# Two attention prologues: matmul work spread between single items, and three low splits behind the first maxima

**Profiler page.** The page is one execution under the profiler, slowest core; times in us unless marked ns, Lnnn a source line. Parts: engine busy times, 40 slices in busy tenths (PEclk is TensorE's granted clock), DMA queues, the critical chain, the costliest instruction groups (busy, mean ns, idle before and its releaser), DMA issues.

```text
span 486.9 us, 6203 instructions; the slowest of 8 cores (481.3 to 486.9 us)
## 1 busy us (share of the span) xinstructions
PE 426.7 (88%) x2248; PEld 215.6 (44%) x2248; DVE 333.8 (69%) x533; ACT 269.6 (55%) x521; POOL 86.5 (18%) x159
## 2 busy tenths in 40 slices
PE   7698859799999999989978998999899999999982
PEld 3464623233333333333436776774366533333331
DVE  5578638698988888880115777774688688995443
ACT  2542337577777777779943243035310478777850
POOL 6233200000314040400123234134000000101111
PEclk9899969899999999999958899899999889999996
DMA  6116437593010110300020000000000000000000
GB/s 176 24 39 133 124 75 170 103 158 80 3 45 6 43 30 19 103 11 5 0 78 0 0 2 1 1 0 1 1 0 5 0 3 3 5 1 5 11 21 13
DMA packets 17023, 18.28 MB, mean 38 GB/s; under 512 B 6022, under 2 KB 12704, under 8 KB 16992
## 3 DMA queue, kind: packets, MB, share of 16 engines
q1 hardware_dynamic: 16768, 17.81, 15.6%
q10 hardware_dynamic: 224, 0.07, 0.1%
HBM read 12.48 MB, written 5.24 MB: 36 GB/s over the span
## 4 chain that ended last, share of the span: by engine, by line
PE 61%; DVE 12%; ACT 12%; DMA 7%; issue 4%; POOL 2%; SPq 2%; ACTq 0%; POOLq 0%; DVEq 0%
PE psum L907 17%; PE psum L931 16%; ACT scratch L865 8%; DVE minus_max L825 5%; PE psum L887 4%; PE psum L575 3%; PE psum L1206 3%; PE psum L1208 2%; PE psum L1207 2%; PE psum L661 2%; PE psum L1188 2%; DMA max_parts<-max_parts 2%; PE psum L898 1%; DMA x_res<-in_x 1%; DMA q_stack<-q_rows 1%
## 5 line engine op out<-in xcount | busy, mean ns | idle before, releaser
L825 DVE TENSOR_REDUCE minus_max<-psum 128x1 f32<-128x1024 f32 x192 | 225.8, 1219 | 47.6 <-PE psum L887 47.0
L865 ACT ACTIVATE scratch<-psum 128x512 f32<-128x512 f32 x384 | 199.4, 608 | 72.4 <-PE psum L931 72.0
L931 PE MATMUL psum<-q_stack,k_stack 50*128 50x512 f32 x256 | 93.1, 464 | 19.7 <-ACT scratch L865 9.5
L907 PE MATMUL psum<-scratch,v_blocks 128*32 128x512 f32 x768 | 106.4, 627 | 3.1 <-ACT scratch L865 1.4
L887 PE MATMUL psum<-k_stack,q_stack 48*128 48x512 f32 x256 | 94.1, 472 | 5.2 <-DVE k_stack L107 3.8
L931 PEld LDWEIGHTS psum<-q_stack,k_stack 50*128 50x128 f32 x256 | 42.2, 191 | 92.6 <-ACT scratch L865 67.4
L931 PE MATMUL psum<-k_stack 50*128 50x512 f32 x128 | 43.9, 462 | 4.4 <-ACT scratch L865 3.3
L887 PEld LDWEIGHTS psum<-k_stack,q_stack 48*128 48x128 f32 x256 | 40.8, 191 | 11.4 <-DVE minus_max L825 5.1
L887 PE MATMUL psum<-k_stack 48*128 48x512 f32 x128 | 44.2, 464 | 1.6 <-DVE k_stack L1584 1.1
L1413 DVE SCALAR_TENSOR_TENSOR scratch<-psum,v_blocks,scratch 128x256 f32<-128x256 f32 x64 | 27.1, 477 | 17.0 <-issue 9.8
L813 POOL TENSOR_TENSOR max_parts<-turned,zeros 128x32 fp32r<-128x32 f32 x12 | 3.0, 252 | 195.0 <-DVE turned L830 195.0
(11 more groups left out here) (169 smaller groups left out, 453.1 us busy)
## 6 DMA issues: line engine op xcount, KB each, us to landing
q_stack<-q_rows SPq DMA_DIRECT2D x14, 192.0 KB, 7.4
k_stack<-k_rows SPq DMA_DIRECT2D x18, 128.0 KB, 5.0
q_rows<-staging SPq DMA_DIRECT2D x9, 256.0 KB
expert_raw<-in_expert_w SPq DMA_DIRECT2D x8, 256.0 KB, 2.9
x_res<-in_x SPq DMA_DIRECT2D x4, 256.0 KB, 5.5
k_rows<-staging SPq DMA_DIRECT2D x4, 256.0 KB
scratch<-in_wq SPq DMA_DIRECT2D x1, 896.0 KB, 4.4
k_rows<-staging SPq DMA_DIRECT2D x4, 128.0 KB
```

The costliest lines, as they stand in the source:

```text
L825: dve.tensor_reduce(m.minus_max[:, par, unit:unit + 1], m.psum[:, bank:bank + 2, :], AX.XY, ALU.max, negate=True).then_inc(self.item_done, 1)
L865: act.activation(self.probs[s % self.P_SLOTS][:, h, :], m.psum[:, self.st_bank(r, i)[0], :], ACT.Exp, scale=SCALE).then_inc(self.exp_done, 1)
L907: ins = pe.matmul(m.psum[h * VW:(h + 1) * VW, self.PV_BANK, :], self.values(r, s, h), self.probs[s % self.P_SLOTS][:, h, :], start=(s == 0 ...
L931: pe.matmul(m.psum[:, bank, :], self.keys(rows, r, h // 2, slice(s * P, (s + 1) * P)), self.queries(rows, r, h // 2, slice(0, HQ)), start= ...
```

**Timings so far.**

- time, median of 3 runs: 490.41 us (490.12 to 491.77)
- the profiled execution's own time: 488.7 us
- its span on the slowest core: 486.9 us
- PE busy: 426.7 us (88%)
- PE weight loads: 215.6 us (44%)
- DVE busy: 333.8 us (69%)
- ACT busy: 269.6 us (55%)
- POOL busy: 86.5 us (18%)

**Reference program.**

```python
def reference(L0_attn_x, L0_attn_mask, L0_attn_Wq, ...):
    x = L0_attn_x
    x = x + _layernorm(_L0_attn_ref(_layernorm(x), ...))   # 16 heads, softmax over 1024 keys, Wout, inner residual
    x = x + _layernorm(_L0_ffn_ref(_layernorm(x), ...))    # 10 gates, top 2, 8 real experts of 256 x 256
    x = x + _layernorm(_L1_attn_ref(_layernorm(x), ...))   # 16 query heads, one key and one value head
    x = x + _layernorm(_L1_ffn_ref(_layernorm(x), ...))    # real(ifft(fft(x) @ w)) + bias
    return x

def _L0_attn_ref(x, mask, Wq, Wk, Wv, Wout):
    q, k, v = ((x @ W).reshape(n, s, H, DH) for W in (Wq, Wk, Wv))
    attn = softmax(einsum('nqhd,nkhd->nqkh', q, k) * scale, axis=-2)
    z = einsum('nqkh,nkhd->nqhd', attn, v).reshape(n, s, d)
    return x + z @ Wout
```

**Patch.** PE's prologue work is no longer done once per place, after two items, but once per item, in 22 slots; the products are cut into groups of three matmuls, or kept whole in some slots, and the order is another: piece 1 goes from place 1 to slots 6 and 7, piece 2 from place 2 to slots 8 and 9, and the values follow in slots 16 to 21. POOL splits pieces 5, 6 and 7 after the first maxima, and SP stores piece 4 after it has sent and fetched them. DVE splits the first half of x ahead of the second set of weight rows. In the second prologue the fold steps go one or two to a slot, and 3 warm matmuls are left of 14.

```diff
     FIRST_DIRECT = 3
+    EARLY_LOWS = 5
...
         self.load_ones(sp)
-        for n in range(3, 5):
-            self.store_piece(sp, n)
+        self.store_piece(sp, 3)
...
         if r == -1:
+            self.store_piece(sp, 4)
             self.store_piece(sp, 5)
             stacks.load_k(sp, m, 2)
             stacks.load_q(sp, m, 2)
...
-        for n in range(len(self.PIECES)):
+        for n in range(self.EARLY_LOWS):
             self.take_low(pool, n)
...
         self.normal_tiles(dve, 0)
-        for i in range(2):
-            dve.wait_ge(self.rows_high, i + 1)
-            dve.tensor_tensor(self.rows_part(i, LOW), m.w_raw[self.ROWS_RAW + i], self.rows_part(i, HIGH).bitcast(F32),
-                              ALU.subtract).then_inc(self.w_rows_ready, 1)
-            if i == 0:
-                self.normal_tiles(dve, 1)
-        for c in range(CHUNKS):
-            dve.wait_ge(self.x_high, c + 1)
-            bank = self.XT_BANK + KC * c
-            dve.tensor_tensor(m.x_parts[c][:, LOW], m.psum[:, bank:bank + KC, :],
-                              m.x_parts[c][:, HIGH].bitcast(F32), ALU.subtract).then_inc(self.x_low, 1)
+        self.rows_low(dve, 0)
+        self.normal_tiles(dve, 1)
+        self.split_low_x(dve, 0)
+        self.rows_low(dve, 1)
+        self.split_low_x(dve, 1)
         self.add_direct(dve, 0)
...
+    def split_low_x(self, dve, c):
+        m, bank = self.m, self.XT_BANK + KC * c
+        dve.wait_ge(self.x_high, c + 1)
+        dve.tensor_tensor(m.x_parts[c][:, LOW], m.psum[:, bank:bank + KC, :],
+                          m.x_parts[c][:, HIGH].bitcast(F32), ALU.subtract).then_inc(self.x_low, 1)
...
+    def products(pe, dst, left, right, chunks=(0, 1)):
+
...
+        for k in chunks:
...
-        pe.wait_ge(self.x_low, c + 1)
-        pe.wait_ge(self.w_rows_ready, self.WEIGHT[kind] + 1)
-        ge(pe, self.rows.done, n - 1)
-        self.products(pe, self.m.psum[:, self.ROWS_BANK + n % 2, :], columns,
-                      lambda a, k: x[:, a, k, :]).then_inc(self.rows.full, 1)
+        if 0 in parts:
+            pe.wait_ge(self.x_low, c + 1)
+            pe.wait_ge(self.w_rows_ready, self.WEIGHT[kind] + 1)
+            ge(pe, self.rows.done, n - 1)
+        ins = self.products(pe, self.m.psum[:, self.ROWS_BANK + n % 2, :], columns, lambda a, k: x[:, a, k, :], parts)
+        if 1 in parts:
+            ins.then_inc(self.rows.full, 1)
 
...
+                    if units and r < 0:
+                        self.hooks.tensor_slot(pe, self, 2 * self.place(r, s) + side)
...
-    DIRECT_AT = {1: 3, 2: 4, 3: 5}
+    WORK_AT = {0: [("piece", 0, (0,))], 1: [("piece", 0, (1,))],
+               2: [("direct", 3, (0,))], 3: [("direct", 3, (1,))],
+               4: [("direct", 4, (0, 1))], 5: [("direct", 5, (0, 1))],
+               6: [("piece", 1, (0,))], 7: [("piece", 1, (1,))],
+               8: [("piece", 2, (0,))], 9: [("piece", 2, (1,))],
+               10: [("piece", 3, (0,))], 11: [("piece", 3, (1,))],
+               12: [("piece", 4, (0,))], 13: [("piece", 4, (1,))],
+               14: [("piece", 5, (0,))], 15: [("piece", 5, (1,))],
+               16: [("values", 0, None)], 17: [("piece", 6, (0, 1))],
+               18: [("values", 1, None)], 19: [("piece", 7, (0, 1))],
+               20: [("values", 2, None)], 21: [("values", 3, None)]}
     ADD_AT = {2: (3,), 3: (4, 5)}
-    PIECE_AT = {0: 0, 1: 1, 2: 2, 4: 3, 5: 4, 6: 5, 7: 6, 9: 7}
-    VALUES_AT = {8: (0, 1), 9: (2,), 10: (3,)}
...
+        if r == -1:
+            for n in range(self.projection.EARLY_LOWS, len(self.projection.PIECES)):
+                self.projection.take_low(pool, n)
         if not 2 <= r < 6:
...
+    def tensor_slot(self, pe, attention, slot):
+        first = self.projection
+        for kind, n, parts in self.WORK_AT.get(slot, ()):
+            if kind == "direct":
+                first.direct(pe, n, parts)
+            elif kind == "piece":
+                first.piece(pe, n, parts)
+            else:
+                first.values(pe, n)
+
...
-    VALUES_AT = 3
     FOLD_BANKS = (6, 5, 6)
-    WARM_AT, WARM_BANK = {6: 3, 8: 2, 9: 2, 10: 7}, 4
-    FOLD_AT = {1: range(0, 3), 2: range(3, 6), 3: range(6, 9), 4: range(9, 12), 5: range(12, 16),
-               7: range(16, 20), 8: range(20, 22), 9: range(22, 24)}
+    VALUES_AT = {7: (0, 1), 9: (2, 3)}
+    FOLD_BANKS = (6, 5, 6)
+    FOLD_AT = {0: (0, 1), 1: (1, 2), 2: (2, 3), 3: (3, 4), 4: (4, 5), 5: (5, 6), 6: (6, 7), 8: (7, 9), 10: (9, 10),
+               11: (10, 11), 12: (11, 12), 13: (12, 13), 14: (13, 14), 15: (14, 16), 17: (16, 18), 18: (18, 21),
+               19: (21, 24)}
+    WARM_AT, WARM_BANK = {16: 1, 20: 1, 21: 1}, 4
...
+    def tensor_slot(self, pe, attention, slot):
+        second = self.attention_before
+        if slot < 2 * (second.UNITS - second.FIRST_UNITS):
+            second.queries(pe, second.FIRST_UNITS + slot // 2, (slot % 2,))
+        if slot in self.VALUES_AT:
+            second.values(pe, 1, self.VALUES_AT[slot])
+        for k in range(*self.FOLD_AT.get(slot, (0,))):
             if k == Fold.STEPS:
                 pe.wait_ge(second.rows.done, second.UNITS)
             self.fold.step(pe, k, self.FOLD_BANKS[k // Fold.STEPS])
-        for _ in range(self.WARM_AT.get(place, 0)):
...
-        second, place = self.attention_before, attention.place(r, s)
+        second, place = self.attention_before, attention.place(r, s) - 1
```

More of the change, by code:

```diff
@@ L463, in vector, with rows_low @@
             self.add_direct(dve, n)
+    def rows_low(self, dve, i):
+        m = self.m
+        dve.wait_ge(self.rows_high, i + 1)
+        dve.tensor_tensor(self.rows_part(i, LOW), m.w_raw[self.ROWS_RAW + i], self.rows_part(i, HIGH).bitcast(F32),
+                          ALU.subtract).then_inc(self.w_rows_ready, 1)
+    def split_low_x(self, dve, c):
[3 more added lines that the diff above has]
+                          m.x_parts[c][:, HIGH].bitcast(F32), ALU.subtract).then_inc(self.x_low, 1)
     def normal_tiles(self, dve, c):
@@ L568, in keep_warm @@
         pe.matmul(m.psum[:, self.WARM_BANK, :], m.warm[:, 0:P], m.warm, start=True, stop=True)
+    BOTH = (0, 1)
     @staticmethod
-    def products(pe, dst, left, right):
-        for k in range(KC):
+    def products(pe, dst, left, right, chunks=(0, 1)):
+        for k in chunks:
             for i, (a, b) in enumerate(((HIGH, HIGH), (LOW, HIGH), (HIGH, LOW))):
@@ L576, in products, with direct @@
         return ins
-    def direct(self, pe, n):
+    def direct(self, pe, n, parts=BOTH):
         kind, pair, c = self.DIRECT[n]
@@ L596, in wait_low_weights, with piece @@
             pe.wait_ge(self.w_low, self.WEIGHT[kind])
-    def piece(self, pe, n):
+    def piece(self, pe, n, parts=BOTH):
         kind, b, c = self.PIECES[n]
         x, w = self.m.x_parts[c], self.m.w_parts[self.WEIGHT[kind]]
[L602 to L606, removed]
+        if 0 in parts:
+            pe.wait_ge(self.x_low, c + 1)
+            self.wait_low_weights(pe, kind)
+            ge(pe, self.raw, n - 1)
+        ins = self.products(pe, self.m.psum[:, self.RING_BANK + n % 2, :],
+                            lambda a, k: w[:, a, k, b * P:(b + 1) * P], lambda a, k: x[:, a, k, :], parts)
+        if 1 in parts:
+            ins.then_inc(self.full, 1)
     def values(self, pe, v):
@@ L1009, in gpsimd @@
             pool.tensor_tensor(low, raw, high.bitcast(F32), ALU.subtract).then_inc(sig.expert_low_ready, 1)
-    def tensor(self, pe, attention, r, s):
[L1012 to L1020, removed]
+    def tensor_slot(self, pe, attention, slot):
[7 more added lines that the diff above has]
+                first.values(pe, n)
+    def tensor(self, pe, attention, r, s):
         if r == attention.halves - 1 and s == 1:
@@ L1030, in scalar @@
         if r == attention.FIRST:
[L1031 to L1037, removed]
+            for slot in sorted(self.WORK_AT):
+                for kind, n, parts in self.WORK_AT[slot]:
+                    if kind == "values":
+                        first.copy_values(act, n)
+                    elif 1 in parts and kind == "direct":
+                        first.take_signed(act, n)
+                    elif 1 in parts:
+                        first.take_high(act, n)
         last = attention.halves - 1
@@ L1505, in wait_free, with queries @@
         pe.wait_ge(self.fold.copied, 3)
-    def queries(self, pe, n):
+    def queries(self, pe, n, chunks=range(KC)):
         pair, i = n // OWN_TILES, n % OWN_TILES
@@ L1511, in queries @@
             pe.wait_ge(self.wq_loaded, 16)
-        ge(pe, self.rows.done, n - 1)
-        for k in range(KC):
+        if 0 in chunks:
+            ge(pe, self.rows.done, n - 1)
+        for k in chunks:
             ins = pe.matmul(self.m.psum[StackRows.ROWS, self.Q_BANK + n % 2, :], self.m.wq1[:, k, HPS * i + pair, :],
                             self.m.xt1[0][:, k, :], start=(k == 0), stop=(k == KC - 1))
-        ins.then_inc(self.rows.full, 1)
```

(7 more changed lines are left out.)

**Estimate beforehand.** It took item 16's query loads to bound the first prologue and DVE's reduces the second. +2.9 us and -2.4 us summed to +0.5 us, giving 490.9 us, between 485.5 and 495 us.

**After the run.** Run time went up by 4.6%.

| | before | after |
|---|---|---|
| time, median | 490.26 us (489.06 to 491.77, 4 runs) | 517.35 us (510.24 to 519.32, 4 runs) |
| profiled execution, span of the slowest core | 486.9 us | 507.7 us (core 6) |
| first transposed scores of the first attention, median of 8 cores | 67.4 us | 79.5 us |
| second prologue, first item to first transposed scores | 34.4 us on all cores | 35.4 us on 3 cores, 44.6 to 44.7 on 3, 49.2 on 2 |

The kernel became slower. The medians lie 27.1 us apart, but two of the four runs after (518.81 and 519.32 us) were in a slower state of the chip, so the ratio that counts is that of the other runs: 1.0463, with a 95% interval of 1.0353 to 1.0573.

A forecast was written before the change was run, and what follows sets the result against it.

The forecast's parts named there:

- +2.9 us: First prologue: net loss, from transposed scores 5.4 us later, less 1.3 us for full clock and 1.2 us for the maxima's trip.
- -2.4 us: Second prologue: about 2.4 us gained by removing 11 of 14 warm matmuls, until DVE's reduces and additions become the limit.
- Ten slots at 1.2 us each: First prologue: ten slots paced by DVE's reduce of 1.22 us, part of putting piece 2's store at about 42 us.
- 8.8 us at half clock, 4.4 us of cost: First prologue, after item 16's stall: clock low for 8.8 us as after the earlier 6.2 us wait, costing 4.4 us.
- The two waits of 2 us for the direct additions: First prologue: two waits of about 2 us each, counted in putting piece 2's store at about 42 us.
- DVE's earlier split of x gains 1.5 us: First prologue: DVE splitting x earlier was put at 1.5 us gained.
- Item 16 would stall, since piece 2 comes later: First prologue: PE reaches item 16 at about 47 us, stalls some 9 us for loads, until about 55.5 us.
- The wait of 6.2 us for the first maxima goes: End of first prologue: POOL splits the maxima earlier, they arrive at about 57 to 60 us, saving up to 6 us.
- 1.2 us shorter: After the first prologue: stores that end earlier leave the next maxima's trip 1.2 us shorter.
- Eleven warm matmuls fewer give 2.4 us: Second prologue: 11 of 14 warm matmuls, 5.4 us, go where PE was full; DVE's limit leaves about 2.4 us gained.

**Why the prediction was wrong.**

I forecast 490.9 us, within 485.5 to 495 us, as the sum of +2.9 us in the first prologue and -2.4 us in the second. The kernel took 517.35 us against 490.26 us, ratio 1.0463 or 22.7 us of loss.

**The main cause** is that PE's work stands in short groups of matmuls between single items. With the two items of a place together again, and so the groups of three joined to six, and everything else as changed, the kernel took 497.8 us, ratio 1.0183 or 9.0 us: 13.7 of the 22.7 us are due to the single items with their short groups. With them in the first prologue alone it took 507.4 us, ratio 1.038 or 18.6 us, so 9.6 us of the loss lie in the first prologue and about 4 us, not clear of the noise, in the second. Two things make a single item dear, and both stand in the timeline of core 2 of the changed kernel, the first four rows at full clock and the others after it fell:

```profile
20.35 0.96 PE L584 MATMUL psum<-q_stack,w_parts 128*128 128x512 f32 x3
21.24 0.73 PE L901 MATMUL psum<-k_stack,q_stack 48*128 48x512 f32 x2
21.89 0.97 PE L584 MATMUL psum<-q_stack,w_parts 128*128 128x512 f32 x3
22.79 0.73 PE L901 MATMUL psum<-k_stack,q_stack 48*128 48x512 f32 x2
...
37.52 1.19 PE L901 MATMUL psum<-k_stack,q_stack 48*128 48x512 f32 x2 [1.82 <-DVE k_stack L107]
38.64 1.65 PE L584 MATMUL psum<-q_stack,w_parts 128*128 128x512 f32 x3
40.22 1.22 PE L901 MATMUL psum<-k_stack,q_stack 48*128 48x512 f32 x2
41.37 1.65 PE L584 MATMUL psum<-q_stack,w_parts 128*128 128x512 f32 x3
```

- *The overlap of the two items is lost.* (An item is two matmuls of 48 rows, the scores of 128 queries against 1,024 keys.) One item takes 0.65 us from its start to that of the next work (21.24 to 21.89 us). Two items together take 0.68 us (four matmuls from 46.82 to 47.50 us, in the run with pairs): their operands lie in rows 0 to 47 and 64 to 111. Two slots with three matmuls each take 3.1 us at full clock (21.24 to 22.79 us is one, 1.55 us), a place with a pair and six matmuls 2.27 us, so each place of this kind loses 0.8 us before the clock plays any part. The Trainium skill, "TensorE: Matmul & The Clock Gate", in its section "Part 3: Packing small matmuls — row/col tiling", says that small matmuls in distinct row groups of the array run at the same time; these traces agree, and the single item is what they cost without it.
- *The clock goes to half and stays there.* A slot then takes 2.73 us in place of 1.55 us. On every core of the changed kernel the clock was at half for 27 to 35 us in one piece, into the slots at the end of the prologue that have six or twelve matmuls, and on three cores for 14 us more before that (core 6 from 21.5 to 35.5 us and from 39 to 73 us). On core 2 the eight slots from 37.52 us took 21.8 us, where at 1.55 us each they would have taken 12.4 us. In the first prologue the fall comes during a short wait for DVE's additions or up to 3 us after it, as ahead of the first item (1.56 us on core 6) or in front of the ninth (1.82 us on core 2); in the second, core 6 fell at 380 us with no wait since 361 us. The kernel before had such waits too, of 1.56 and 2.26 us, and some of its cores dipped behind them, but it was back at 1.00 on all eight between 50 and 60 us, where the changed kernel was at 0.50 on all eight. What is new is that the clock does not come back while single items alternate with three matmuls. With six matmuls between the same single items the clock was 1.00 on all eight cores in the same 10 us and a slot took 2.25 us, less than the 2.73 us of the slot with half the work. No run has pairs of items between groups of three, so it is open whether single items are needed for the low clock or short groups are enough. The same page's section "A second HAM failure mode: psum-queue depth-cycling" tells of a kernel whose PE idles for moments between groups of matmuls, so that its clock goes up and down; these traces agree in that the clock was low while PE's records were nearly full, and differ in that between groups of three it did not go up and down: it stayed down for 27 to 35 us at a time.

Point by point:

- *"Ten slots at 1.2 us each", with DVE's reduce as the pace: the step that failed.* PE, not DVE, set the pace: its part of a slot was 1.55 us at full clock, over DVE's 1.22 us, and 2.73 us at half. A slot of 1.2 us is about half of a place with a pair (2.27 us), that is, a slot without the lost overlap. PE reached item 16 at 59.3 us on core 2 and 68.3 us on core 6, and not at about 47 us.
- *8.8 us at half clock, 4.4 us of cost, behind the one stall of item 16: failed too.* The two waits of 2 us for the direct additions were in the sum without a price for the clock. In the changed kernel it fell behind waits of 1.6 to 1.8 us, long before item 16, and stayed low for 27 to 35 us. The 8.8 us were also read from one core of the kernel before: on its seven others the clock stayed at half for some 20 us from the wait for the first maxima on.
- *DVE's earlier split of x gains 1.5 us: more came.* The first item began at 20.3 us and not at 24.1 us (medians of the cores), 3.8 us earlier. It was the one part that did better than forecast, and the rest of the prologue lost it again.
- *Item 16 would stall, since piece 2 comes later: right in mechanism, and hidden.* I put the item at 55.5 us, after a stall of some 9 us. With pairs of items and the changed order it came at 54.1 to 56.9 us on the eight cores, after waits of 6.0 to 8.2 us for the queries, with half clock behind it. In the changed kernel PE itself was so late (68.3 us on core 6) that no wait for the queries was left. The new order without single items cost 5.0 us (493.73 against 488.48 us, ratio 1.0103, the second prologue as before), where I had +2.9 us.
- *The wait of 6.2 us for the first maxima goes: right, but worth nothing.* With POOL's and SP's order alone on the kernel before, a wait of some 2 us was left, the scores began 4.7 us earlier and the time did not move (488.93 against 489.61 us, ratio 1.000). The next maxima were sent 7.5 us earlier (core 1), behind the same six stores of the last pieces, and took 7.9 us from the issue of their store to their fetch in place of 1.5 us. PE then waited 4.1 us for them, and from 90 to 100 us its clock was at 0.50 to 0.81 on the eight cores, where seven had 1.00 before. I had even counted this trip as 1.2 us shorter.
- *Eleven warm matmuls fewer give 2.4 us: right only where the clock holds.* Alone on the kernel before, they shortened the second prologue from 34.4 to 31.9 us on the one core that kept its full clock, and to 33.3 to 33.5 us on the seven whose clock dipped (to 0.83 to 0.91 over 10 us). The time stayed at 0.9982 (0.9946 to 1.0017). The sum had no term for that clock. With the changed order and pairs of items the prologue took 35.8 to 37.3 us, and the clock was at 0.50 to 0.84 on all cores between 360 and 370 us; with single items it took 35.4 us on the three cores that kept their clock and 44.6 to 49.2 us on the five that did not.

By the ratios the loss of 22.7 us divides into 5.0 us for the first prologue's new order, 4.0 us for the second's, 9.6 us and 4.1 us for their single items. They add up because each is a difference of neighbours in one chain of kernels, which proves nothing; each is uncertain by some 3 to 7 us (an estimate from the intervals of the ratios), and only the first and the third are clear of that. How the cost of the single items divides between lost overlap and low clock wasn't measured apart, and why three cores kept their clock in the second prologue is open.

**What to carry to other kernels.**

Before work is spread more evenly between small matmuls, look for what those matmuls do together: the distance from one start to the next work, for one item and for two, tells it (0.65 and 0.68 us here), and a busy figure doesn't. When PE's groups become shorter, the granted clock of that stretch has to be part of the sum, at both levels, even where PE's records show it busy. And a wait that is taken away is worth only what the next trip on the same DMA queue leaves of it: here 4.7 us were won at the first one, 1.9 us were left at the next on one core, and none in the time.

**What the runs showed of the hardware that I had not expected.**

- A slot with more work took less time: with 42 matmuls added in 14 slots, a slot of twice the work went from 2.73 to 2.25 us, as the granted clock was 1.00 and not 0.50. The whole stretch gained little or nothing (transposed scores at 79.2 us, against 79.5 and 83.3 us in two kernels without the added matmuls), its slowest core reached them only at 88.4 us, and the whole kernel was 5 us slower (512.4 against 507.4 us).
- Behind the same wait, cores kept the low clock for different lengths: in the kernel before, half clock lasted some 10 us from the wait for the first maxima on one core and some 20 us on the seven others.
- The cores of one execution differ in this. In the changed kernel the second prologue took 35.4, 44.7 or 49.2 us with the same instructions, by whether and when the clock fell. The two ends are these, of the view of all cores:

```profile
core 2: 492.1 us, clock 0.940
...
core 6: 507.7 us, clock 0.908
```
